# Weight layout in blocks of 512 columns, back projections by column block, and a new order of loads and normalisation in a transformer block on eight cores

### Which function is being tuned?

```
xn = layernorm(x)
q = (xn @ Wq) in 16 heads;  k = xn @ Wk;  v = xn @ Wv
attn = softmax(causal(q k^T / sqrt(128))) @ v @ Wo + bo
ffn = (silu(xn @ w_gate.T) * (xn @ w_up.T)) @ w_down.T
out = x + attn + ffn
```

### Which lines change?

All weights but those of keys and values lie in DRAM as blocks of 128 rows by 512 columns, so that a load reads pieces of 2 KB; before, a piece was a whole row of 8 KB (chunks) or 32 KB (back projections). A back projection goes by column block first and row tile second, its weights are loaded in four parts, each as soon as the column block before has been multiplied, and the output leaves by column block. A chunk is loaded at a time computed ahead (`load_at`): six slots after its buffer is free, or five slots before its first use, whichever is earlier. In the first 16 slots the own tiles are normalised and turned at other places, slots 8 to 11 are computed in two halves, and from slot 14 on a tile of the other core is normalised within the slot two before its use, in place of after it. The diff, with declarations and counters left out:

```diff
@@ -35,9 +35,9 @@
 OTH_AT = {16 + 2 * i: NT + i for i in range(NT)}
-OWN_KV_AT = {11: 0, 13: 1}
-
-NORM_AFTER = {13: NT, **{16 + 2 * i: NT + 1 + i for i in range(NT - 1)}}
+OWN_KV_AT = {13: 0, 15: 1}
+
+NORM_IN = {14 + 2 * i: NT + i for i in range(NT)}
 BIAS_IN = 14
...
@@ -123,8 +121,8 @@
                     k += 1
                     j += 1
             else:
-                for tt in range(NT):
-                    for es in range(4):
+                for es in range(4):
+                    for tt in range(NT):
                         n_v += 1
                         self.freed.append(("v", n_v))
                         self.k_tile[kind, what, tt, es] = k
@@ -143,6 +141,23 @@
         kv_slots = sorted([*OTH_AT, *OWN_KV_AT])
         self.kv_n = {j: i + 1 for i, j in enumerate(kv_slots)}
         self.n_kv = len(kv_slots)
+
+
+        first_use = {}
+        for j, sl in enumerate(self.slots):
+            first_use.setdefault(self.chunk[sl[:3]], self.k_slot[j])
+        is_slot = set(self.k_slot.values())
+        end_of, now = [], 0
+        for n in range(k):
+            now += 18 if n in is_slot else 4
+            end_of.append(now)
+        self.load_at = {}
+        for n in range(N_CHUNK, len(self.chunk)):
+            at = self.chunk_end[n - N_CHUNK]
+            goal = min(end_of[at - 1] + 6 * 18, end_of[first_use[n] - 1] - 5 * 18)
+            while end_of[at] <= goal:
+                at += 1
+            self.load_at[n] = at
         late = [j for j, sl in enumerate(self.slots) if sl[0] != "q" and sl[1] == BIAS_IN]
         self.bias_at = {late[2 * tt + 1]: tt for tt in range(NT)}
@@ -153,12 +168,12 @@
...
-    wq_d = nc.dram_tensor("wq_l", [16, 128, 2048], F32, kind="ExternalInput").ap()
+    wq_d = nc.dram_tensor("wq_l", [16, 4, 128, 512], F32, kind="ExternalInput").ap()
...
-    wd_d = nc.dram_tensor("wd_l", [16, 128, 8192], F32, kind="ExternalInput").ap()
+    wo_d = nc.dram_tensor("wo_l", [4, 16, 128, 512], F32, kind="ExternalInput").ap()
+    wg_d = nc.dram_tensor("wg_l", [64, 4, 128, 512], F32, kind="ExternalInput").ap()
+    wu_d = nc.dram_tensor("wu_l", [64, 4, 128, 512], F32, kind="ExternalInput").ap()
+    wd_d = nc.dram_tensor("wd_l", [16, 16, 128, 512], F32, kind="ExternalInput").ap()
...
@@ -287,7 +302,7 @@
         def sync_program(E):
             for t in range(NT):
                 if t >= 4:
-                    E.wait_ge(d_gu[t - 2], 16)
+                    E.wait_ge(d_gu[3 + (t - 4) // 2 * 2], 16)
                 E.dma_start(out=x_tile(t), in_=x_own_d[t * 128:(t + 1) * 128, :]).then_inc(d_own[t], 16)
             E.wait_ge(d_wkv, 16)
             for t in range(NT, 2 * NT):
@@ -304,11 +319,16 @@
                                       in_=prob(sub)).then_inc(d_pt[sub.n % N_PROB], 16)
             E.wait_ge(p_av, len(C.pair_of))
             E.dma_start(out=bo_sb, in_=bo_d).then_inc(d_bo, 16)
+            y_cols = y_d.rearrange("(tt p) c -> p tt c", p=128)
+            y_done = y_sb[:, :].rearrange("p (tt c) -> p tt c", tt=NT)
+            for es in range(3):
+                E.wait_ge(v_ring, C.freed[C.k_tile["down", 15, NT - 1, es]][1])
+                E.dma_start(out=y_cols[:, :, es * 512:(es + 1) * 512],
+                            in_=y_done[:, :, es * 512:(es + 1) * 512]).then_inc(d_out, 16)
             for tt in range(NT):
                 E.wait_ge(v_ring, C.freed[C.k_tile["down", 15, tt, 3]][1])
-                E.dma_start(out=y_d[tt * 128:(tt + 1) * 128, :],
-                            in_=y_sb[:, tt * 2048:(tt + 1) * 2048]).then_inc(d_out, 16)
-            E.wait_ge(d_out, 16 * NT)
+                E.dma_start(out=y_cols[:, tt, 1536:2048], in_=y_done[:, tt, 1536:2048]).then_inc(d_out, 16)
+            E.wait_ge(d_out, 16 * (NT + 3))
         def gpsimd_program(E):
             chunk_src = {}
@@ -319,16 +339,19 @@
             def load_chunk(n):
                 if n >= N_CHUNK:
-                    E.wait_ge(p_ring, C.chunk_end[n - N_CHUNK])
-                E.dma_start(out=gu_ring[:, n % N_CHUNK * 2048:(n % N_CHUNK + 1) * 2048],
-                            in_=chunk_src[n]).then_inc(d_gu[n % N_CHUNK], 16)
-
-            def load_back(n):
+                    E.wait_ge(p_ring, C.load_at[n])
+                E.dma_start(out=gu_ring[:, n % N_CHUNK * 2048:(n % N_CHUNK + 1) * 2048].rearrange(
+                                "p (q c) -> p q c", q=4),
+                            in_=chunk_src[n].rearrange("q p c -> p q c")).then_inc(d_gu[n % N_CHUNK], 16)
+
+            def load_back(n, i):
+
                 if n:
-                    kind, what = C.back[n - 1]
-                    E.wait_ge(p_ring, C.k_tile[kind, what, 7, 3] + 1)
+                    E.wait_ge(p_ring, C.k_tile[(*C.back[n - 1], 7, i)] + 1)
                 kind, what = C.back[n]
-                E.dma_start(out=wd_sb[:, :], in_=(wd_d if kind == "down" else wo_d)[what]).then_inc(d_wd, 16)
+                E.dma_start(out=wd_sb[:, i * 2048:(i + 1) * 2048].rearrange("p (q c) -> p q c", q=4),
+                            in_=(wd_d if kind == "down" else wo_d)[what, 4 * i:4 * i + 4].rearrange(
+                                "q p c -> p q c")).then_inc(d_wd, 16)
             def rstd(t):
                 E.wait_ge(v_eps, t + 1)
@@ -347,27 +370,25 @@
             rstd(3)
             load_chunk(4)
             load_chunk(5)
-            rstd(4)
             load_chunk(6)
-            rstd(5)
             load_chunk(7)
-            rstd(6)
+            for t in range(4, 8):
+                rstd(t)
             E.dma_start(out=wkv_sb, in_=wkv_d).then_inc(d_wkv, 16)
-            rstd(7)
-            load_back(0)
-
-
-            events = [(C.chunk_end[n - N_CHUNK], 0, n) for n in range(N_CHUNK, len(C.chunk))]
+            for i in range(4):
+                load_back(0, i)
+
+
+            events = [(C.load_at[n], 0, n) for n in range(N_CHUNK, len(C.chunk))]
             for n in range(1, len(C.back)):
-                kind, what = C.back[n - 1]
-                events.append((C.k_tile[kind, what, 7, 3] + 1, 1, n))
-            for j, t in NORM_AFTER.items():
-                events.append((C.k_slot[j] + 1, 2, t))
+                events += [(C.k_tile[(*C.back[n - 1], 7, i)] + 1, 1, (n, i)) for i in range(4)]
+            for j, t in NORM_IN.items():
+                events.append((C.k_slot[j], 2, t))
             for _, which, n in sorted(events):
                 if which == 0:
                     load_chunk(n)
                 elif which == 1:
-                    load_back(n)
+                    load_back(*n)
                 else:
                     rstd(n)
@@ -497,18 +518,18 @@
             def back(kind, what):
                 n = C.back.index((kind, what))
-                E.wait_ge(d_wd, 16 * (n + 1))
+                E.wait_ge(d_wd, 64 * (n + 1))
                 if kind == "wo":
                     E.wait_ge(a_av, 16 * (what + 1))
-                for tt in range(NT):
-                    if kind == "down" and tt % 4 == 0:
-                        E.wait_ge(v_ring, C.v_hact[what, 3, tt // 4])
-                    for es in range(4):
+                for es in range(4):
+                    for tt in range(NT):
+                        if kind == "down" and es == 0 and tt % 4 == 0:
+                            E.wait_ge(v_ring, C.v_hact[what, 3, tt // 4])
                         out = bank_free(C.k_tile[kind, what, tt, es])
                         for i in range(4):
                             lhs = (hact[:, i * 1024 + tt * 128: i * 1024 + (tt + 1) * 128]
                                    if kind == "down" else qa(4 * what + i, tt))
-                            mm = E.matmul(out, lhs, wd_sb[:, i * 2048 + es * 512: i * 2048 + (es + 1) * 512],
+                            mm = E.matmul(out, lhs, wd_sb[:, es * 2048 + i * 512: es * 2048 + (i + 1) * 512],
                                           start=(i == 0), stop=(i == 3))
                         mm.then_inc(p_ring, 1)
@@ -528,20 +549,21 @@
             transposes(2)
             transposes(3)
             part(0, 2, 4)
-            group(1)
-            group(2)
+            for j in range(1, 6):
+                group(j)
             transposes(4)
-            group(3)
+            group(6)
             transposes(5)
-            group(4)
-            group(5)
+            group(7)
+            part(8, 4, 6)
+            part(9, 4, 6)
             transposes(6)
-            group(6)
+            part(10, 4, 6)
+            part(11, 4, 6)
             transposes(7)
-            group(7)
-            E.wait_ge(v_xnt, NT)
-            E.wait_ge(a_xnt, NT)
-            for j in range(8, 16):
+            for j in range(8, 12):
+                part(j, 6, 8)
+            for j in range(12, 16):
                 slot(j)
             back("down", 0)
             j = 16
...
             def after_slot(j):
                 after_group(j)
                 if j in C.kv_n:
                     kv_out(j)
-                if j in NORM_AFTER:
```

(70 more changed lines are left out.)

### What did one profiled run look like?

The page is one execution under the profiler, slowest core; times in us unless marked ns, Lnnn a source line. Parts: engine busy times, 40 slices in busy tenths (PEclk is TensorE's granted clock), DMA queues, the critical chain, the costliest instruction groups (busy, mean ns, idle before and its releaser), DMA issues.

```text
span 1839.8 us, 25627 instructions; the slowest of 8 cores (1811.7 to 1839.8 us)
## 1 busy us (share of the span) xinstructions
PE 1747.7 (95%) x8752; PEld 839.3 (46%) x8752; DVE 1028.4 (56%) x1864; ACT 371.0 (20%) x726; POOL 96.9 (5%) x186
## 2 busy tenths in 40 slices
PE   4599789997999999999999999999889999999998
PEld 2354454443444444444444444444444444444443
DVE  4326333574655666646676665576665745545625
ACT  3311320312223122133111313312203120000000
POOL 1010000000000000000000000000000000000000
PEclk8899889998999999999999999999999999999999
DMA  9484434649657475476546756636748473454224
GB/s 231 105 158 92 103 69 73 101 71 112 98 101 114 73 124 91 83 120 112 95 71 96 124 86 115 115 60 121 95 54 130 72 153 52 74 92 92 46 46 183
DMA packets 181372, 184.22 MB, mean 100 GB/s; under 512 B 156800, under 2 KB 156928, under 8 KB 175360
## 3 DMA queue, kind: packets, MB, share of 16 engines
q0 software_dynamic: 23760, 118.50, 38.3%
q1 hardware_dynamic: 157200, 63.99, 18.6%
q10 hardware_dynamic: 288, 0.10, 0.0%
HBM read 254.90 MB, written 8.39 MB: 143 GB/s over the span
## 4 chain that ended last, share of the span: by engine, by line
PE 90%; DVE 3%; ACT 2%; DMA 2%; issue 1%; POOL 0%; SPq 0%; DVEq 0%; ACTq 0%; POOLq 0%
PE ring L460 50%; PE ring L511 30%; PE avps L488 4%; PE score L475 3%; DMA probsT<-probs 2%; DVE ln_st L668 2%; ACT probs L561 2%; PE turn L390 1%; PE avps L390 1%; ACT probs L611 0%; DVE stats L712 0%; PE score L428 0%; PE score L421 0%; POOL ln_st L335 0%; PE ring L445 0%
## 5 line engine op out<-in xcount | busy, mean ns | idle before, releaser
L460 PE MATMUL ring<-xnT,gu_ring 128*128 128x512 bf16 x4592 | 1041.0, 383 | 0.0
L460 PEld LDWEIGHTS ring<-xnT,gu_ring 128*128 128x128 bf16 x4592 | 452.8, 99 | 530.4 <-issue 19.5
L746 DVE TENSOR_TENSOR y_sb<-y_sb,ring 128x512 f32<-128x512 f32 x640 | 436.2, 688 | 100.3 <-PE ring L511 98.8
L511 PE MATMUL ring<-wd_sb,hact 128*128 128x512 bf16 x2048 | 444.8, 379 | 0.6 <-DVE y_sb L746 0.6
L511 PEld LDWEIGHTS ring<-wd_sb,hact 128*128 128x128 bf16 x2048 | 200.2, 98 | 242.6 <-issue 1.1
L611 ACT ACTIVATE probs<-score,stats 128x1024 bf16<-128x1024 f32 (+2 forms) x192 | 171.8, 895 | 635.6 <-DVE stats L709 626.1
L709 DVE TENSOR_REDUCE stats<-score 128x1 f32<-128x1024 f32 (+3 forms) x128 | 131.1, 1024 | 123.8 <-PE score L475 117.2
L693 DVE SCALAR_TENSOR_TENSOR gated<-gated,ring 128x512 f32<-128x512 f32 x128 | 87.4, 683 | 151.4 <-ACT gated L592 151.4
L706 DVE TENSOR_TENSOR score<-score,mask_sb 128x256 f32<-128x256 f32 x128 | 55.4, 433 | 208.5 <-PE score L475 208.5
L697 DVE SCALAR_TENSOR_TENSOR hact<-gated,ring 128x512 bf16<-128x512 f32 x128 | 87.6, 684 | 141.6 <-PE ring L460 141.0
L592 ACT ACTIVATE gated<-ring 128x512 f32<-128x512 f32 x128 | 76.3, 596 | 396.6 <-PE ring L460 392.8
(11 more groups left out here) (52 smaller groups left out, 483.3 us busy)
## 6 DMA issues: line engine op xcount, KB each, us to landing
gu_ring<-wg_l POOLq DMA_DIRECT2D x64, 512.0 KB, 6.3
gu_ring<-wu_l POOLq DMA_DIRECT2D x64, 512.0 KB, 5.7
wd_sb<-wd_l POOLq DMA_DIRECT2D x16, 2048.0 KB, 13.9
y_sb<-x_own SPq DMA_DIRECT2D x8, 1024.0 KB, 12.5
probsT<-x_oth SPq DMA_DIRECT2D x8, 1024.0 KB, 7.6
gu_ring<-wq_l POOLq DMA_DIRECT2D x16, 512.0 KB, 5.8
wd_sb<-wo_l POOLq DMA_DIRECT2D x4, 2048.0 KB, 14.2
y<-y_sb SPq DMA_DIRECT2D x8, 1024.0 KB, 3.9
```

The lines of the kernel that those rows point to most:

```text
L460: mm = E.matmul(out, w[:, dc * 128:(dc + 1) * 128], xnT[:, dc * 1024 + th * 512: dc * 1024 + (th + 1) * 512], start=(dc == 0), stop=(dc == ...
L511: mm = E.matmul(out, lhs, wd_sb[:, i * 2048 + es * 512: i * 2048 + (es + 1) * 512], start=(i == 0), stop=(i == 3))
L746: E.tensor_add(ysl, ysl, ring[k % N_RING]).then_inc(v_ring, 1)
```

### How fast was the old version?

| | us |
|---|---|
| profiled execution, its own time | 1841.43 |
| span of its slowest core (core 5) | 1839.8 |
| spans of the eight cores | 1811.7 to 1839.8 |
| TensorE busy with matmuls | 1747.7 (95%) |
| VectorE busy | 1028.4 (56%) |
| ScalarE busy | 371.0 (20%) |
| GpSimd busy | 96.9 (5%) |

### What was expected?

The prediction took the kernel as bound by TensorE (90% of the span), its largest wait being for ScalarE's normalised tiles. 1841 - 13 - 24 - 18 - 2 + 2 = 1786 us, 80% range 1766 to 1815.

### Did it help?

Four executions of the changed kernel took 1779.41, 1781.84, 2035.83 and 2061.35 us (median 1908.84), four of the kernel before 1836.94 to 2021.44 us (median 1913.24). The profiled execution took 1779.41 us, its span was 1777.9 us; the cores' spans lie between 1770.2 and 1777.9 us.

A forecast was written before the change was run, and what follows sets the result against it.

The forecast's parts named there:

- the base: Whole kernel: the profiled execution's 1841 us, from which all terms of the forecast were subtracted or added.
- Slots 16 to 31: Second stage, 161.9 to 269.12: of 30 us lost, 24 us come off as statistics start two slots ahead.
- 6 us of gaps: Second stage: what the forecast left standing, taking 24 us off where 30 us are lost.
- First 16 slots: First stage, 36.88 to 134.27: groups 1 to 5 before tile 4 and split slots 8 to 11 take 13 us off.
- the 26 us seen to be lost: First stage, 97.4 us long: about 26 us are idle time and matmuls at a lower granted clock.
- The wait for DMA transposes: Behind a down projection, when a 2 MB load goes out: loading by quarters during the projection takes 18 us off.
- the 17.26 us: Wait for a DMA transpose just behind a down projection; a similar gap lies near 1300 us.
- The last store: End of the kernel: the last store shrinks to a quarter, 2 us off.
- The pieces of 2 KB: Weight loads: about five times as many packets, 35 ns more each, add some 11% DMA time, mostly hidden; 2 us back.
- the 2 us set down for it: Weight loads: 2 us given back for the DMA time that smaller pieces cost.
- The forecast's rival: Weight loads: 1 KB packets at half a 5 KB one's cost fill 92%, about 1960 us; slower by over 2%: 0.07.

### Why the prediction came out as it did

Main cause: TensorE no longer stands still, and then runs at a lower clock, while a tile of the other core (128 rows) is normalised. This gave 30.5 of the 61.9 us of span. With these tiles normalised one slot ahead of their use again, and nothing else put back, the kernel took 1804.97 us in place of 1779.41, and slots 16 to 31 took 103.3 us in place of 76.7.

The forecast was 1786 us, counted from the profiled execution's 1841, and the executions on which the ratio of 0.968 rests took 1779.41 and 1781.84. Its range, 1766 to 1815 us, does not hold the median of all four, 1908.84 us. The step that failed there is the base: one profiled execution stood for all, and what the others add was put at nothing without a reason, though two of the three other times then known of the kernel before were 1985.49 and 2021.44 us. The runs showed the same of the changed kernel: in the executions of 2035.83 and 2061.35 us the four cores of one die took 2014.0 to 2059.7 us at a granted clock of 0.84 to 0.87, the four of the other die 1769.1 to 1775.4 us at 0.99. The change does not touch this, and why the clock falls on one die stays open.

*Slots 16 to 31: 24 us forecast, 30.5 measured.* This is the largest part, and the forecast had its mechanism right: statistics that start one slot earlier. It kept 6 us of gaps that did not remain. Chain before, for one tile of the other core, and TensorE's own timeline at the end of it:

```profile
208.64 0.54 issue
209.18 2.48 DVE ln_st L668 x4
...
212.43 0.57 POOL ln_st L335
...
213.46 2.10 ACT probs L561
...
215.81 0.61 PE turn L390 x8
...
217.00 5.00 PE ring L460 x16
```

```profile
215.81 0.61 PE L390 MATMUL turn<-id_sb,probs 128*128 128x128 bf16 x8 [2.17 <-ACT probs L561]
```

The chain takes 7.2 us up to the turning of the tile (its transposes on TensorE). TensorE has other matmuls for most of that time and then stands still for 2.17 us. The group behind takes 5.00 us, where after the change every group takes 3.45. The windows tell why: TensorE's busy time is the second number behind the window, the granted clock the third from the end. The first two rows are before, the last is the same stretch after:

```profile
218.00:220.00 2.00, 2.00 (x6) 0.76 (x5) 0.00 (x0) 0.11 (x1) 0.00 (x0) 0.50 1.10 279
161.90:269.12 107.22, 89.33 (x641) 50.70 (x639) 37.37 (x73) 31.32 (x39) 8.46 (x15) 0.89 0.48 104
```

```profile
148.50:225.20 76.70, 76.70 (x641) 46.38 (x639) 36.76 (x73) 29.86 (x39) 7.77 (x12) 1.00 0.62 127
```

Behind the gap the clock is at the lower of its two levels (1.2 and 2.4 GHz), 0.50. So of the 30.5 us only 17.9 were standing still (107.2 less 89.3); the other 12.6 are the same 641 matmuls at a mean clock of 0.89 in place of 1.00. Closing the gaps gave both back.

*First 16 slots: 13 us forecast, 13.4 measured.* TensorE's waits for normalised tiles in this stretch fell from 20.8 to 6.8 us. With the old order of these slots alone the first down projection started 14.9 us later and the time was 1790.73 us. The 13 was a choice, half of the 26 us seen to be lost, so that it fits this closely is in part luck.

*The wait for DMA transposes: 18 us forecast, 19.7 measured, on the slowest core.* The size was near, the reason given only half. The forecast took the 17.26 us that a transpose needed to land for TensorE's wait, which was 8.6 us at most. TensorE's waits in this stretch before were two for transposes and eleven for the softmax:

```profile
PE avps L488 <- DMA probsT<-probs: 15.1, 2, 8.6
PE score L475 <- ACT probs L611: 9.1, 11, 3.1
```

ScalarE, which computes the softmax, itself waited 17.3 us for transposes. After the change these waits of TensorE were 3.5 and 3.4 us, together 17.3 us less, and ScalarE waited for no transpose. So the size fits in part by luck.
The forecast put the term down to loading the back weights by quarters. With these alone put back behind the projection the time was 1777.46 to 1781.74 us, nothing lost; with the chunk loads early as well it was 1787.04 to 1792.23 us, and a transpose on one core took 17.43 us to land between 2 MB and three chunk loads. So the quarters are not needed as long as the chunks come late. Whether quarters alone would do is left likely: chunks early with quarters took 1781 us twice and 1802 us twice, the latter without a trace and with two cores at a clock of 0.98. The two load times together account for about half of the term; what the other half is stays open.
The waits fall on some cores of an execution, and the time is that of the slowest of eight: before, the shortest span was 1811.7 us and the longest 1839.8, after 1770.2 and 1777.9. The shortest core, which waited for no transpose before or after, gained 41.5 us, the longest 61.9; the 20 us between are this term.

*The last store: 2 us off forecast, 1.8 us on measured.* This step failed in sign. The last piece is 256 KB in place of 1 MB, but it did not land sooner: 3.8 us (median of the last two), where 1 MB took 3.9. And it was issued late. The last addition ended at 1771.92 us, the last store was issued at 1774.2; before, at 1835.60 and 1835.7. The stores of the last pieces (duration of an issue in ns, min/median/max, first and last start in us), after and before:

```profile
L330 SPq DMA_DIRECT2D y<-y_sb x8: 502/1162/1196, 1765.9 to 1774.2; - x8
```

```profile
L309 SPq DMA_DIRECT2D y<-y_sb x8: 332/332/344, 1811.5 to 1835.7; - x8
```

When TensorE had ended, 2.23 MB still moved, before 1.33 MB; the 2 MB of the column block before had been issued only at 1765.1 us, less than 1 us ahead of the first piece. That the full queue is what made each issue take 1.16 us is argued, not shown: no run put the stores back alone.

*The pieces of 2 KB: 11% more DMA time forecast, 10.5 points measured* (38.3% to 48.8%), hidden, as the forecast had it. With rows again, and all else as changed, the share was 42.1%, so only 6.7 of the 10.5 points belong to the pieces of 2 KB; that the forecast fits is in part luck. The time with rows was 1775.94 to 1777.12 us, not longer than with pieces (1779.41 and 1781.84): the layout is no part of the gain at these load times, and the 2 us set down for it do not show apart. The forecast's rival, pieces that cost half of what a row did, would have put the queue at 92%.
The Trainium skill (DMA: Bandwidth & Descriptors, Queues, rings and completion order) says that each DMA engine goes round between the queues packet by packet; by that, smaller packets could have let the transposes through sooner. At the new load times this case shows no such gain (waits of 1.0 us with rows, 3.5 with pieces, on the slowest core).

### What carries over to other kernels?

Where one engine is 95% busy, look for the slices in which it is not, and count a serial chain (here 7.2 us of statistics and normalising for each tile) against the work that stands between its start and its use: one slot ahead was too late, two were enough. Count the lower clock behind each gap with it (here 12.6 of 30.5 us). When several changes of timing come together, put each back alone and then together: here, by the profiles, one of the two load times sufficed, and no single undoing would have shown what both did. And forecast from all executions known, not from the profiled one alone.

### What did the runs show of the hardware that was not expected?

A DMA transpose with a median of 3.8 us to landing took 17 to 24 us where 2 MB and three loads of 512 KB were issued within some 25 us, and not on all cores of the same execution. More small packets cost little: five times the packets of the weight queue (23760 to 118416) raised its share from 38.3% to 48.8%, and an issue on GpSimd went from 0.53 to 0.74 us. Eight stores of 256 KB behind one of 2 MB took 5.6 us to land (median), stores of 1 MB without one 3.9, and SyncE needed 1.16 us to issue each in place of 0.33. A standstill of TensorE of 2.17 us was followed by a clock of 0.50 in the group behind it.
